# Two edge-network passes: turned picks, biases on VectorE, two root chains, and one-hots one step earlier

## The edit

In the first pass (`enc`) the picks are turned as in the second: `gather` writes into one of now two hidden banks (`NH`), the spilled row is added by one product, and VectorE's copy, its buffer and the transposes go. The output biases, until now a product of ones with a bias row that opened each PSUM group, are added by VectorE, which takes the outputs out of PSUM in ScalarE's place (`leave0`, `leave1`, with `lane_out`, the biases less their mean); ScalarE keeps the squares. The roots become two chains of 35 columns each. VectorE's, ScalarE's and TensorE's orders in the first pass are rearranged for this. In the second pass `picks` of group `s + 2` stand at step `s`, ahead of `norm1`; those of group `s + 1` stood at step `s`, likewise ahead of `norm1`. Two signals of the sorting pass become one. The core of the diff:

```diff
-        NH = 1 if enc else 5
+        NH = 2 if enc else 5
...
-            def gathered_(k, x, s, before):
...
-                    dve.tensor_copy(g_sb[p][:, 0:n_], ps_g[:, 0:n_]).then_inc(vg.sem, 1)
...
+            def leave0(k, x, s, before):
+                c, e = PARTS5[s]
+                dve.wait_ge(to.sem, to.at(f"{s}", k))
...
+                dve.tensor_tensor(unit0(x)[:, c:e, :], ps_o0[:, 0:width(s)].rearrange("p (c f) -> p c f", f=D),
+                                  lane_out[:, 0:1, :].broadcast_to([LANES, e - c, D]), ALU.add).then_inc(v0.sem, 1)
...
+            def leave1(k, x, s, before):
...
+                dve.tensor_tensor(unit1[:, c:e, :], ps_o1[(x + s) % 2 % NB][:, 0:width(s)].rearrange("p (c f) -> p c f", f=D),
+                                  lane_out[:, 1:2, :].broadcast_to([LANES, e - c, D]), ALU.add).then_inc(v1.sem, 1)
...
+            def roots0(k, before):
...
+                v, r, w = (stat[:, n, 0:CELLS] for n in (1, 0, 2))
+                dve.tensor_scalar(v, v, 1.0 / D, EPS, ALU.mult, ALU.add).then_inc(vr.sem, 1)
+                newton(dve, vr, "dev0", k, v, r, w)
...
             def body(k, x, before):
...
                 for s in G_ALL:
+                    if not enc and main and s < NG - 2:
+                        picks(k - 1, y, s + 2, before - 1)
                     if main and enc:
                         norm0(k - 1, y, s)
-                    if enc and main and s:
-                        gathered_(k - 1, y, s - 1, before - 1)
-                    if main and 1 <= s < NG - 1:
+                    if enc and main and 1 <= s < NG - 1:
                         picks(k - 1, y, s + 1, before - 1)
                     if out_:
                         norm1(k - 2, x, s)
...
+            def body_enc(k, x, before):
+                y = 1 - x
+                new, main, out_ = inside(k), mains(k, before), outs(k, before)
+                for s in range(NG + 3):
+                    if main and s < NG:
+                        norm0(k - 1, y, s)
+                    if main and 1 <= s < NG - 1:
+                        picks(k - 1, y, s + 1, before - 1)
+                    if out_ and s < NG:
+                        norm1(k - 2, x, s)
...
+                    if new and 2 <= s < NG + 2:
+                        leave0(k, x, s - 2, before)
+                    if main and s >= 3:
+                        leave1(k - 1, y, s - 3, before - 1)
+                    if new and s >= 3:
+                        var0(k, x, s - 3)
+                    if main and s >= 4:
+                        var1(k - 1, y, s - 4)
+                    if new and s == NG:
+                        windows(k, x, before)
+                        picks(k, x, 0, before)
+                    if new and s == NG + 1:
+                        picks(k, x, 1, before)
+                if new or main:
+                    roots0(k, before)
+                if main:
+                    var1(k - 1, y, 4)
+                if new or main:
+                    roots(k, before)
...
-                act.activation(unit0(x)[:, c:e, :].rearrange("p c f -> p (c f)"), ps_o0[:, 0:width(s)], ACT.Copy).then_inc(ao.sem, 1)
...
             def out0(k, x, s, before):
                 if s or before:
-                    pe.wait_ge(ao.sem, group_at(ao, "copy", k, s, 1))
-                pe.matmul(ps_o0[:, 0:turned(s)], ones3[:, :], row3["eenc1"][:, 0:turned(s)], start=True, stop=False)
+                    pe.wait_ge(v0.sem, group_at(v0, "leave", k, s, 1))
...
             def gather(k, x, s, before):
...
-                                pe.matmul(to_, pick[p][:, h, here], parts[:, SPAN * c + h, r, :], start=h == 0 and r == 0, stop=False)
...
             def body(k, x, before):
...
                     if main and s < NG:
-                        (gather if enc else gather_turned)(k - 1, y, s, before - 1)
-                    if not enc and main and 1 <= s < NG + 1:
-                        hidden1_turned(k - 1, y, s - 1, before - 1)
+                        gather(k - 1, y, s, before - 1)
                     if new and s < NG:
                         hidden0(k, x, s, before)
+                    if main and 1 <= s < NG:
+                        hidden1(k - 1, y, s - 1, before - 1)
...
-                    if enc and main and 2 <= s < NG + 2:
-                        hidden1(k - 1, y, s - 2, before - 1)
-                    if enc and main and s >= 3:
-                        out1(k - 1, y, s - 3, before - 1)
-                    if not enc and main and 2 <= s < NG + 2:
+                    if main and 2 <= s < NG + 2:
                         out1(k - 1, y, s - 2, before - 1)
```

More of the change, by code:

```diff
@@ L215, in _gnn @@
     lane_bias = sb("lane_bias", [LANES, 2, D])
+    lane_out = sb("lane_out", [LANES, 2, D])
     disorder = sb("disorder", [1, 1], I32)
@@ L329, in _ @@
             load(lane_more[:, :], ins["L2_gnn_edge_blk_beta"][0].unsqueeze(0).broadcast_to([LANES, D]))
+            for n, b in enumerate((ins["L2_gnn_edge_enc_b1"], ins["L2_gnn_edge_blk_b1"][0])):
+                load(lane_out[:, n, :], b.unsqueeze(0).broadcast_to([LANES, D]))
             load(lane_bias[:, 1, :], ins["L2_gnn_edge_blk_beta"][1].unsqueeze(0).broadcast_to([LANES, D]))
@@ L470, in _ @@
                         dve.wait_ge(split, n)
+            dve.tensor_reduce(lane_mean[:, :], lane_out[:, :, :], axis=AX.X, op=ALU.add).then_inc(split, 1)
+            dve.wait_ge(split, n + 1)
+            dve.tensor_scalar(lane_mean[:, :], lane_mean[:, :], -1.0 / D, None, ALU.mult).then_inc(split, 1)
+            dve.wait_ge(split, n + 2)
+            for part in range(2):
+                dve.tensor_scalar(lane_out[:, part, :], lane_out[:, part, :], lane_mean[:, part:part + 1], None, ALU.add).then_inc(split, 1)
+            dve.wait_ge(split, n + 4)
             dve.tensor_reduce(span[:, 0:1], span_t[:, :], axis=AX.X, op=ALU.max).then_inc(ordered, 1)
@@ L962, in _ @@
                 dve.wait_ge(flushed, 7)
[L963 removed]
+                dve.wait_ge(iota_placed, 1)
                 dve.tensor_copy(ps_iota, iota128[:, :]).then_inc(iota_placed, 1)
[L965 removed]
+                dve.wait_ge(iota_placed, 2)
                 def body(k, x, before):
@@ L1707, in chain @@
             return Chain(signal, again * len(steps) * of, steps)
+        LEFT = ["leave0"] + [f"{w}{g + n}" for g in range(4) for w, n in (("leave", 1), ("var", 0))] + ["var4"]
         th = chain(shared("mlp_hidden0_t"), [f"{g}" for g in G_ALL])
@@ L1719, in sorted_mlp @@
         ah = chain(shared("mlp_act0_s"), [f"{g}" for g in G_ALL])
-        ao = chain(shared("mlp_out0_s"), [f"{w}{g}" for g in G_ALL for w in ("copy", "square")])
+        ao = chain(shared("mlp_square0_s"), [f"square{g}" for g in G_ALL])
         au = chain(shared("mlp_first_or_part0_s"), [f"{g}" for g in G_ALL])
         aH = chain(shared("mlp_act1_s"), [f"{g}" for g in G_ALL])
-        aO = chain(shared("mlp_out1_s"), [f"{w}{g}" for g in G_ALL for w in ("copy", "square")])
+        aO = Chain(shared("mlp_out1_s"), again * 5 * BLOCKS, [f"{w}{g}" for g in G_ALL for w in (("square",) if enc else ("copy", "square"))])
         aw = chain(shared("mlp_second_or_part1_s"), [f"{g}" for g in G_ALL])
@@ L1727, in sorted_mlp @@
         z1 = chain(shared("mlp_unit0_or_less_v"), [f"{g}" for g in G_ALL])
-        z2 = chain(shared("mlp_var0_or_part2_v"), [f"{g}" for g in G_ALL])
+        z2 = Chain(shared("mlp_var0_or_part2_v"), again * len(LEFT) * BLOCKS, [f"{g}" for g in G_ALL])
         ax = chain(shared("mlp_widen_s"), ["ready"] + [f"{g}" for g in G_ALL])
@@ L1731, in sorted_mlp @@
         vu = chain(shared("mlp_unit0_or_less_v"), [f"{g}" for g in G_ALL])
-        vg = chain(shared("mlp_gathered_v"), [f"{g}" for g in G_ALL] + ["spill"])
         vw = chain(shared("mlp_unit1_v"), [f"{g}" for g in G_ALL])
-        v0 = chain(shared("mlp_var0_or_part2_v"), [f"{g}" for g in G_ALL])
-        v1 = chain(shared("mlp_var1_v"), [f"{g}" for g in G_ALL])
-        vr = chain(shared("mlp_rsqrt_v"), rsqrt_names("dev"), BLOCKS + 1)
+        v0 = chain(shared("mlp_var0_or_part2_v"), LEFT)
+        v1 = Chain(shared("mlp_var1_v"), again * len(LEFT) * BLOCKS, LEFT if enc else [f"var{g}" for g in G_ALL])
+        vr = Chain(shared("mlp_rsqrt_v"), again * 2 * RSQRT_STEPS * (BLOCKS + 1), (rsqrt_names("dev0") if enc else []) + rsqrt_names("dev"))
         vx = chain(shared("mlp_window_v"), ["part0", "less0", "part1", "part2"])
@@ L1787, in sorted_mlp, with hidden_bank @@
         if enc:
-            ps_h0, ps_o0, ps_u, ps_w, ps_g = (ps(k)[0] for k in ("h0", "o0", "u", "w", "g"))
+            ps_h0, ps_o0, ps_u, ps_w = ps("h0")[0], ps("o0")[0], ps("u")[0], ps("w")[0]
         ps_h1, ps_o1, ps_sum = ps("h1", NH), ps("o1", NB), ps("sum")[0]
-        def hidden_bank(s):
-            return ps_h1[0 if enc else s]
+        def hidden_bank(x, s):
+            return ps_h1[(x + s) % 2 if enc else s]
         def inside(k):
@@ L1812, in pairs @@
```

(97 more changed lines are left out.)

31 lines of the change are left out of this document (20 added, 11 removed).

## The computation

```python
e = _ln(_mlp(edge_feat, edge_enc_w0, ...), edge_enc_g, edge_enc_beta)
for s in range(2):
    ce = concatenate([e, n[senders], n[receivers]], axis=-1)          # 3 * 64 wide
    e = e + _ln(_mlp(ce, edge_blk_w0[s], edge_blk_b0[s], edge_blk_w1[s], edge_blk_b1[s]), edge_blk_g[s], edge_blk_beta[s])
    agg = segment_sum(e, receivers)
    ...                                                               # node side: n = n + _ln(_mlp([n, agg]))
# _mlp(x) = silu(x @ w0 + b0) @ w1 + b1 ; _ln(x) = (x - mean) * rsqrt(var + 1e-5) * g + b
```

## Where the time went without the edit

| | us |
|---|---|
| time, median of 3 (lowest to highest) | 19621.87 (19609.85 to 19623.08) |
| profiled execution, its time and span | 19566.84, 19565.1 |
| first edge-network pass, first to last product | about 7800 to 13400 |
| - busy in 7800 to 13400: TensorE, VectorE, ScalarE | 5230.3, 2860.1, 3002.6 |
| second pass | about 13800 to 17190 |
| - busy in 13800 to 17190: TensorE, VectorE, ScalarE | 2944.4, 2537.8, 1474.6 |
| - ten blocks of it, 15000 to 15306: TensorE, VectorE, ScalarE | 266.2, 229.4, 134.8 |

### One profiled run, no edit

One profiled execution on the slowest core, in us unless ns is written; L12 is line 12 of the kernel. 1 busy time (PEld: TensorE's weight loads), 2 busy tenths in 40 slices (PEclk: granted clock), 3 DMA queues, 4 the chain that ended last, 5 costly groups with the idle time before them and its releaser, 6 DMA issues. The chain is left out here.

```text
span 19565.1 us, 554887 instructions
## 1 busy us (share of the span) xinstructions
PE 15327.3 (78%) x201524; PEld 13584.2 (69%) x201524; DVE 13631.8 (70%) x32755; ACT 8118.9 (41%) x17256; POOL 5402.7 (28%) x4543
## 2 busy tenths in 40 slices
PE   2777777777768995999999999997788888856665
PEld 1666666666656994888888888886566666646565
DVE  3777777777757995555554555544677777769899
ACT  0444444444432331555555555553344444421111
POOL 1888888878850110111111111110000000001111
PEclk9566566656557996999999999997899999967676
DMA  2222222222223551444444444442344444427676
GB/s 57 55 55 58 55 56 55 56 57 56 56 47 112 157 157 57 109 109 109 110 108 110 108 110 111 108 109 73 123 140 140 140 140 140 139 62 210 171 211 180
DMA packets 1402755, 2062.56 MB, mean 105 GB/s; under 512 B 764952, under 2 KB 938022, under 8 KB 1359282
## 3 DMA queue, kind: packets, MB, share of 16 engines
q1 hardware_dynamic: 1089098, 1709.41, 27.9%
q0 software_dynamic: 218240, 197.29, 9.1%
q10 hardware_dynamic: 94544, 142.53, 2.0%
HBM read 1521.71 MB, written 523.16 MB: 105 GB/s over the span
## 5 line engine op out<-in xcount | busy, mean ns | idle before, releaser
L769 POOL DMA_INDIRECT records<-e_sort_rec,e_sort_index x3300 | 4044.3, 1226 | 1070.4 <-issue 1000.7
L1106 PE MATMUL e_sort_acc<-e_sort_thirds,e_sort_hot 128*128 128x48 f32 x7260 | 1574.8, 414 | 318.9 <-DVE e_sort_hot L933 295.8
L1106 PEld LDWEIGHTS e_sort_acc<-e_sort_thirds,e_sort_hot 128*128 128x128 f32 x7260 | 1557.1, 332 | 351.4 <-DVE e_sort_hot L933 325.9
L2463 POOL DMA_DIRECT2D states<-e_s_second_t x550 | 475.5, 865 | 4775.4 <-ACT e_s_second_t L2160 4432.3
L2305 PE MATMUL e_s_ps_g<-e_s_parts,e_s_pick 128*128 128x64 bf16 x32670 | 1453.4, 199 | 265.3 <-DVE e_s_g_sb L1964 253.9
L2305 PEld LDWEIGHTS e_s_ps_g<-e_s_parts,e_s_pick 128*128 128x128 bf16 x32670 | 1328.7, 102 | 328.4 <-DVE e_s_g_sb L1964 290.5
L2454 POOL DMA_INDIRECT e_s_spill<-send,e_s_lists x220 | 233.5, 1061 | 4259.6 <-PE e_s_ps_h L2365 3213.1
L1964 DVE COPY e_s_g_sb<-e_s_ps_g 128x512 f32<-128x512 f32 x440 | 303.4, 690 | 1508.8 <-PE e_s_ps_h L2324 1376.5
L1947 DVE TENSOR_SCALAR e_s_pick<-e_s_rows,lane_below 128x1024 bf16<-128x1024 bf16 (+1 forms) x3300 | 1245.7, 434 | 3.1 <-PE e_s_ps_h L2347 3.1
L1023 ACT ACTIVATE e_sort_away<-iota,e_sort_slots 128x128 f32<-128x128 f32 x3850 | 1170.8, 388 | 10.7
L2375 PEld LDWEIGHTS e_s_ps_o<-w_eblk,e_s_act 128*128 128x128 f32 x7920 | 1040.9, 192 | 169.7 <-issue 146.5
(11 more groups left out here) (550 smaller groups left out, 37462.5 us busy)
## 6 DMA issues: line engine op xcount, KB each, us to landing
e_s_rows<-rows_d SPq DMA_DIRECT2D x330, 1088.0 KB, 5.3
e_s_hot<-hots_d SPq DMA_DIRECT2D x550, 560.0 KB, 3.8
e_s_to_rows<-rows_d SPq DMA_DIRECT2D x220, 608.0 KB, 5.2
e_s_rows<-rows_d SPq DMA_DIRECT2D x220, 544.0 KB, 4.0
e_s_rows<-rows_d SPq DMA_DIRECT2D x220, 512.0 KB, 4.9
e_s_to_rows<-rows_d SPq DMA_DIRECT2D x220, 512.0 KB, 5.8
states<-e_s_first_t ACTq DMA_DIRECT2D x440, 256.0 KB
states<-e_s_second_t POOLq DMA_DIRECT2D x440, 256.0 KB
```

The lines of the kernel that those rows point to most:

```text
L769: pool.indirect_dma_start(records, bass.IndirectOffsetOnAxis(ap=index[x][:, t:t + 1], axis=0), rec[x][:, t, :], None,).then_inc(written[x] ...
L1106: mm = pe.matmul(acc[sum_bank(c)][:, sum_at(c)], hot[:, c, :], thirds[:, c, :, :].rearrange("p h f -> p (h f)"), start=False, stop=last an ...
```

## Timing with the edit

Change in run time: -1.6%.

The changed kernel takes 19301.8 us (median of 4 runs, 19291.5 to 19310.7) against 19616.2 us: ratio 0.984, 95% interval 0.9824 to 0.9855, so 314 us or 1.6% less. The profiled execution's span is 19309.0 us, before 19565.1. Forecast was 18110 us.

What follows compares the result with a forecast made beforehand. TensorE was taken to bound the first pass, VectorE its near rival: 380 us per ten blocks saves 1.39 ms over 110 blocks, the second pass some 0.12; 19.62 - 1.51 = 18.11 ms, range 17800 to 18500 us.

Steps and rivals of the forecast that it cites:

- VectorE's load in the first pass: First pass: less 27.6 us of copies, plus some 61 of evictions and 25 of roots, some 310 us per ten blocks.
- the smaller of the two terms: Second pass: one-hots made one step earlier return some 0.12 ms, beside 1.39 ms from the first pass.
- TensorE's work in the first pass: First pass: without old gather, copy wait, transposes and bias products, TensorE falls from 473 to about 335 us per ten blocks.
- the forecast's own share, TensorE 88% busy: First pass: TensorE 88% busy, as in the second pass (266 of 306 us), giving 380 us per ten blocks.
- The block's end: First pass: last eviction, its square, both root chains and the next norm won't overlap fully; second chain about 25 us.
- VectorE's evictions, forecast as a plain cost: First pass: two evictions with a bias added to VectorE, some 61 us per ten blocks with their short groups.
- The second pass, forecast at half: Second pass: half of the 21.1 us one-hot wait returns, the rest going to VectorE's later norms and splits; some 0.12 ms.
- The strongest way to slower: First pass: a less busy TensorE loses its clock; at half clock 335 us become some 640, time some 21.0 ms; slower 0.03.
- Its lower end: Whole kernel: a full overlap of the engines gives 17.8 ms, the low end of the range 17800 to 18500 us.

## Afterwards

### Why the prediction was wrong

The forecast was 18110 us; it came to 19301.8. The direction was right and so was VectorE's load in the first pass (about 310 us in ten blocks forecast, 304 measured), but the gain was a fifth of the 1.51 ms forecast. That the kernel came out clearly faster at all is mostly owed to the second pass, the smaller of the two terms. The main cause of the measured gain is the new order of VectorE in the second pass: with the one-hots there made a step earlier and nothing else changed, the kernel took 19368.2 us against 19607.1, that is 239 of the whole change's 314 us. The first pass, from which 1.39 ms were forecast, gave 57 us (5626 to 5569).

**The step that failed: TensorE's work in the first pass.** It was forecast to fall from 473 to 335 us in ten blocks, by subtracting busy times of groups: 131.7 + 89.5 us for the old gather, and 96.1 + 35.3 + some 10 for the turned one. These times are each the union of one group's intervals, and two groups that alternate, nine products of one and three of the other, cover the same time twice. A product of the old gather is recorded for 193 ns in the median, but the 96 of a group of eight cells ran from 10007.42 to 10010.23 us, 29 ns apart. The timeline gives the true price: 2.81 us for eight cells not turned, 2.78 us turned. Nothing was to be had there, where about 80 of the 138 us had been counted.

The Trainium skill's page "TensorE: Matmul & The Clock Gate" (section "Step-by-step: what each phase is for") says that one product's drain overlaps the next one's fill, so that a stream costs less than its latencies. The 29 ns beside a recorded 193 agree. The section "Wait — 56ns, not 53.3ns?" of the same page of the Trainium skill puts a floor of about 25 ns between starts however few columns a product has. The 29 ns at 64 columns lie near it.

**What the products were really worth.** By starts in the timelines, a block loses 1.90 us of bias products and 1.98 us of transposes, and takes on 0.36 us for the spilled row and 0.12 us net in its gathers: 3.4 us a block, 374 us over 110 blocks. In ten blocks that is 34 us off 473 and not 138. With some 440 us in place of 335 the forecast's own share, TensorE 88% busy, gives 500 us for ten blocks, and 504 were measured; that the two are so close is partly luck, as the following shows.

**Where most of these 374 us went.** Over the first pass TensorE's busy time fell by only 215 us (5253.8 to 5038.5) and its idle time rose by 158 (374 in 5628 us, then 532 in 5571). So 57 came out as time and 158 went into waits. The rest, 159 by difference, fits products that ran slower: the granted clock was 0.97 in the pass before and 0.94 after. A block's end shows both: TensorE was busy 2.84 of 7.40 us, and in the 6.60 us after it the granted clock was 0.56; the next gather took 5.0 us, idle time left out, instead of 2.78. From these figures an estimate: with levels of 1 and 0.5, means of 0.97 and 0.94 are some 340 and 670 us at the lower level, and 330 us more of work at the gather's slower rate lose up to some 150 us.

**The block's end, which the forecast named but did not price as time.** It put a second root chain at about 25 us in ten blocks into the sum of VectorE, an engine that was to have time to spare, and let a general 88% stand for all of TensorE's waits. TensorE's busy share came out at 90%, but this says little, since slower products count as busy. VectorE is busy almost without a gap at a block's end (12.7 of the 14.0 us up to the next block's first norm, in the one looked at), so what it does there is time: with the roots of the first pass back in one chain and all else of the change kept, the kernel took 19123.0 us, 179 less than with two. Moving the last evictions ahead of the next block's one-hots didn't help: the kernel took 19566.9 us. TensorE's wait went from the eviction to the norm and the one-hots, VectorE lost work that had filled a wait of its own, and the granted clock in the pass fell from 0.94 to 0.92.

**Turning the picks with the earlier output product was no gain by itself.** The forecast added up the parts of the change as if each stood alone. With turned picks and their earlier output product alone, on the kernel before, the time was 20012.4 us, 405 slower: TensorE waited 667 us in all for a copy by ScalarE that stood behind another copy and a square. In the whole change VectorE's evictions, forecast as a plain cost, stand in place of that copy, and the first pass took 5569 us instead of 6023. How much of the difference is theirs, how much that of the bias products that go with them, and what another order of ScalarE would give is open.

**The second pass, forecast at half.** Some 0.12 ms were expected, the rest to be lost to VectorE's later norms and splits. Nearly all of it stayed, 242 us (3377 to 3135): TensorE's wait for a one-hot fell from 21.1 to 2.1 us in ten blocks, and that for the splits was 13.3 us in both.

**The strongest way to slower** was a fall to the lower clock throughout; it came, but only in a few us around the blocks' ends; over the pass the granted clock was 0.94.

**The range.** Its lower end, 17.8 ms for a full overlap, does not follow from the forecast's own terms: 335 us per ten blocks and the 0.12 ms of the second pass give 17.62.

### What to carry to other kernels

Don't add or subtract busy times of groups of products that alternate: take one unit of the work from the timeline, from the start of its first product to the start of what follows, before and after. When an engine that runs in program order is what the others wait for at the end of every block, price all that it does between the last result and the next block's first input as time, and look at what fills its waits before moving it. Where one engine waits for another at the same place in each block, an earlier place in the order of the engine that has time to spare can be worth more than the removal of work.

### What was not expected of the hardware

Six products with 512 streamed columns and 72 with 128, one-hots all, against 64-wide weights took as long (2.78 us) as 96 products with 64 streamed columns and 128-wide weights (2.81 us). The same gather ran at 5.0 us, idle time left out, after TensorE had been busy 2.84 of 7.40 us, at a granted clock of 0.56. At every second block's start, where the loop over pairs of blocks turns, TensorE stood 2.4 us in the mean and up to 3.0 with no release that the profile shows (121.8 us in 51 waits), where before the same place cost 14.7 us in 51; why it grew was not tried.
